# A four-phase graph-and-FFN kernel: head update moved behind the first gate block, one more Newton step, last statistics moved ahead of a phase border

### Which function is being tuned?

```python
x = x + _L0_gnn_ref(_layernorm(x), src, dst, W, att)      # attention, 4 heads
x = x + _L0_ffn_ref(_layernorm(x)[None], ...)[0]          # experts + shared MLP
x = x + _L1_gnn_ref(_layernorm(x), edge_index, ...)       # two graph convolutions
x = x + _L1_ffn_ref(_layernorm(x)[None], ...)[0]          # routed FFN

# _L0_ffn_ref
gates = softmax(x @ gW + gb)
topv, topi = top_k(gates, 2)
topw = softmax(topv)
sel = take_along_axis(experts_mlp(x, ...), topi)          # 3 layers, relu
return shared_mlp(x, ...) + sum(sel * topw)

# _layernorm
return (x - mean(x)) / sqrt(var(x) + 1e-5)
```

### What does the change do?

Three things. In `inverse_root` the Newton step is done four times instead of three. The division of the heads, their addition to X, the statistics and the inverse root of batch LAST_DATA stand after `gates(0)`, `gated(0)`, `combine(0)`, and the statistics and root of batch 0, instead of before them, and so directly ahead of the loop. The statistics of the last batch (U - 1) are taken at the end of the expert phase instead of at the start of the convolution phase, where a drain now signals `eps_set`.

```diff
@@ inverse_root, in moe_phase @@
                     v.drain()
-                    for _ in range(3):
+                    for _ in range(4):
                         v.scalar_tensor_tensor(out=square[:, :], in0=root[:, :], scalar=-0.5, in1=root[:, :], op0=ALU.mult, op1=ALU.mult)
                         v.drain()
                         v.tensor_tensor(out=square[:, :], in0=square[:, :], in1=half[:, :], op=ALU.mult)
@@ VectorE, in moe_phase @@
                 normalize_batch(v, X, H, MV, rstd, 0, h_ready, t_ready, dve, True)
                 normalize_batch(v, X, H, MV, rstd, 1, h_ready, t_ready, dve, False)
-
-                head_shares(v, k)
-                add_heads(v, k, LAST_DATA)
-                batch_stats(v, X, st, mv, MV, LAST_DATA)
-                inverse_root(rstd, LAST_DATA)
                 gates(0)
                 gated(0)
                 combine(0)
                 batch_stats(v, X, st, mv, MV, 0)
                 inverse_root(k.rstd, 0)
+
+                head_shares(v, k)
+                add_heads(v, k, LAST_DATA)
+                batch_stats(v, X, st, mv, MV, LAST_DATA)
+                inverse_root(rstd, LAST_DATA)
                 with dve.Fori(2, U) as i:
                     normalize_batch(v, X, H, MV, rstd, i, h_ready, t_ready, dve, False)
                     gates(i - 1)
@@ end of VectorE's part of moe_phase @@
                 combine(U - 1)
+                batch_stats(v, X, st, mv, MV, U - 1)
@@ start of VectorE's part of convolutions_phase @@
                 v.memset(eps[:, :], EPS)
-                batch_stats(v, X, st, mv, k.MV, U - 1)
-                v.nop().then_inc(eps_set, 1)
+                v.drain().then_inc(eps_set, 1)
```

### What does the profiler show before the change?

One profiled execution on the slowest core, in us unless ns is written; L12 is line 12 of the kernel. 1 busy time (PEld: TensorE's weight loads), 2 busy tenths in 40 slices (PEclk: granted clock), 3 DMA queues, 4 the chain that ended last, 5 costly groups with the idle time before them and its releaser, 6 DMA issues. The chain is left out here.

```text
span 1853.3 us, 35846 instructions
## 1 busy us (share of the span) xinstructions
PE 1632.6 (88%) x11947; PEld 1401.9 (76%) x11947; DVE 1074.3 (58%) x1931; ACT 1096.8 (59%) x2005; POOL 71.0 (4%) x93
## 2 busy tenths in 40 slices
PE   5777777599999999988999899999999999994496
PEld 5666666599999999985666699987777887773364
DVE  5599888489999999984454312223322122667611
ACT  1387777688888888873334456556665555652121
POOL 2000000000000000000000100000000000011312
PEclk9887788699999999998999899999999999997698
DMA  7325555164040304003000244445554444564200
GB/s 196 88 68 152 169 153 165 57 153 115 15 99 15 99 15 99 1 1 83 1 0 1 73 117 104 118 108 131 133 136 118 118 103 118 149 177 121 63 15 21
DMA packets 130997, 169.98 MB, mean 92 GB/s; under 512 B 13820, under 2 KB 122530, under 8 KB 130879
## 3 DMA queue, kind: packets, MB, share of 16 engines
q1 hardware_dynamic: 120096, 155.59, 32.0%
q0 software_dynamic: 6368, 9.36, 2.1%
q10 hardware_dynamic: 4414, 3.47, 0.8%
HBM read 114.57 MB, written 53.76 MB: 91 GB/s over the span
## 5 line engine op out<-in xcount | busy, mean ns | idle before, releaser
L1567 PE MATMUL ps_sets<-arena,kinds 125*125 125x195 bf16 x2500 | 448.9, 247 | 31.9 <-DVE kinds L1499 30.9
L1463 ACT ACTIVATE kinds<-ed_rows,es_mask 125x625 bf16<-125x625 f32 x500 | 365.2, 808 | 61.8 <-PE ps_sets L1573 31.4
L1573 PE MATMUL ps_sets<-arena,kinds 125*125 125x195 bf16 x2300 | 398.5, 249 | 0.0
L1567 PEld LDWEIGHTS ps_sets<-arena,kinds 125*125 125x125 bf16 x2500 | 343.7, 137 | 38.8 <-DVE kinds L1499 38.3
L2436 ACT ACTIVATE onewide<-ring 125x625 fp32r (+1 forms) x375 | 256.9, 721 | 194.1 <-PE oneps L2205 190.8
L1573 PEld LDWEIGHTS ps_sets<-arena,kinds 125*125 125x125 bf16 x2300 | 309.6, 135 | 0.0
L2205 PE MATMUL oneps<-oneparts_b,onewide 125*125 125x512 f32 x1250 | 293.0, 395 | 0.0
L2205 PEld LDWEIGHTS oneps<-oneparts_b,onewide 125*125 125x125 f32 x1250 | 231.2, 186 | 59.6 <-DVE onefull L2304 2.5
L1494 DVE TENSOR_TENSOR kinds<-kinds,blk 125x2500 bf16<-125x2500 bf16 x120 | 182.4, 1520 | 37.3 <-ACT kinds L1463 32.1
L811 PE MATMUL ps_hist<-X 128*125 128x125 bf16 x1250 | 125.1, 260 | 58.2 <-DVE X L727 55.6
L1499 DVE TENSOR_TENSOR kinds<-blk,kinds 125x2500 bf16<-125x2500 bf16 (+1 forms) x110 | 167.6, 1523 | 8.2
(11 more groups left out here) (371 smaller groups left out, 2084.1 us busy)
## 6 DMA issues: line engine op xcount, KB each, us to landing
ring<-counts SPq DMA_DIRECT2D x50, 683.6 KB
ring<-countsT SPq DMA_DIRECT2D x50, 683.6 KB
countsT<-tr SPq DMA_DIRECT2D x25, 683.6 KB
blk<-counts SPq DMA_DIRECT2D x20, 546.9 KB
counts<-blk SPq DMA_DIRECT2D x3, 3418.0 KB
counts<-blk_odd SPq DMA_DIRECT2D x2, 3418.0 KB
ed_rows<-ed_dram SPq DMA_DIRECT2D x16, 273.4 KB
ring<-counts SPq DMA_DIRECT2D x50, 79.3 KB
```

Source lines behind the costliest of these rows:

```text
L1463: a.activation(kinds[:, slots(m)[0] + s, 0, :], ed_b[:, h, :], ACT.Relu, scale=MASK_SCALE, bias=k.es_mask[:, t0 + s, h:h + 1]).then_inc(ma ...
L1567: t_.matmul(out[0], kind[0], z[0], start=(t == 0), stop=False)
L1573: last = t_.matmul(out[1], kind[1], z[1], start=False, stop=(t == T - 1))
```

### What were the times without the change?

| what | us |
|---|---|
| median of 3 runs | 1855.03 |
| lowest and highest | 1852.27, 1855.11 |
| the profiled execution | 1855.03 |
| its span | 1853.3 |
| busy: TensorE | 1632.6 (88%) |
| busy: VectorE | 1074.3 (58%) |
| busy: ScalarE | 1096.8 (59%) |
| expert phase, first VectorE instruction to last add to X | 832.88 to 1036.69 |
| statistics of the last batch, in the convolution phase | 1040.54 to 1043.04 |

### Faster or slower?

Change in run time: +0.8%.

The changed kernel takes 1871.2 us (median of 4, 1863.04 to 1871.77), the kernel before 1854.75 us in the same comparison (median of 4): +16.4 us, ratio 1.008 with a 95% interval of 1.0063 to 1.0096, that is +11.7 to +17.8 us. The profiled execution of the changed kernel is one of its quicker ones (1866.18 us, span 1864.5 us), so its total is 11.2 us above the profiled execution of before and not 16.4. The four executions compared lie high among the 13 on record for the changed kernel, whose median is 1868.97 us, 14.2 us above the kernel before.

What follows compares the result with a forecast made beforehand. VectorE, ending last between an add to X and the next gate logits, was taken to bound the expert loop. Block 9.7 + Newton steps 2.9 + clock 3.0 = 15.6 us, 1855.0 to about 1870.6; predicted 1870.5 us, range 1866 to 1874.

Steps and rivals of the forecast that it cites:

- The block, forecast at 9.7 us, one for one: Expert phase, ahead of the loop: the moved VectorE block delays batch 1's gate logits by its full 9.7 us.
- Nothing gained at the head: Head of expert phase: block was hidden, VectorE 1.7 us early for first logits from TensorE; removing it there gains nothing.
- The strongest way to the other side: Expert phase: freed head moves batch 0 up 9.7 us, clock holds, statistics hide; about 1855 us; chance of same 0.03.
- Extra Newton steps on the path, 2.9 us: Expert loop: 0.72 us per step, two before first iteration's logits, one each before next two, none counted before last batch.
- The clock, 3 us from some 6 us at half speed: TensorE after the longer stall: clock returns at 0.50 for some 6 us, losing about 3 us of matmul work.
- The statistics at the border, 0: Expert-to-convolution border: last statistics only change sides, as ScalarE waited for them there too; 0 us.

### Why was the prediction right: the loss is VectorE work on the one path where VectorE ends last?

**The main cause.** The changed kernel is 16.4 us slower (1871.2 against 1854.75 us), for the most part because the head block of batch 3 (division of its attention heads, their addition to X, statistics and inverse root) now stands between batch 0's last addition to X and batch 1's gate logits. ScalarE waits for these logits in program order, and TensorE can't run far past it with two PSUM banks. In the traces ScalarE's wait there grew from 1.17 to 12.62 us and the cycle from one batch's last addition to the next from 38.21 to 51.80 us. With the block alone moved that cycle was 49.58 us, 11.4 us longer, and the time +8.8 us (5.9 to 11.9). With everything changed but the block one place earlier, ahead of batch 0's additions, it was 38.92 us and the time that of the kernel before (1854.49 against 1854.64 us). So it is not that the work was delayed, nor that anybody needed batch 3 sooner; it is which gap it falls into.

**The block, forecast at 9.7 us, one for one.** Right: with the block alone moved, still with three Newton steps, ScalarE's wait grew by 9.69 us (10.86 less 1.17).

**Nothing gained at the head.** The forecast was that taking the block out of its old place, where it was hidden in a wait for TensorE, frees nothing. No run contradicts it, though two traces alone would have suggested otherwise: the head of the phase took 50.62 us before and 48.67 us after. The short head came up with the block in its old place too (48.18 us with only the Newton step added), and the long one with the block gone from there (50.53 us with the block ahead of the additions, 50.82 us in the control with the loop iteration written out). Its two forms go with the DMA of the expert biases and with the clock: in the five traces with a head of 50.5 to 50.9 us ScalarE waited 5.15 to 5.69 us for the last bias, in the four with 48.2 to 48.7 us it waited 4.23 to 4.80 us, and in the kernel before the next 8 matmuls, most of them at 0.50, took 4.00 us, in the changed kernel 2.76 us. With one trace per kernel, how often each form comes in each kernel stays open, and so does a share of some 2 us in the totals. The strongest way to the other side, that the freed head gives the 9.7 us back, did not happen in any run.

**Extra Newton steps on the path, 2.9 us.** Two steps were counted ahead of the logits of batch 1, one each ahead of the next two and none ahead of the last. The stages agree: the cycles of batches 2 and 3 grew by 0.72 and 0.71 us, that of batch 4 by nothing, and with only the fourth step added the first three cycles grew by 0.72, 0.73 and 0.73 us. The total time does not: with that step alone the kernel took 1854.74 us against 1854.64 us, and the interval, -2.0 to +1.5 us, ends below the 2.1 us of its cycles. With all changes and the block one place earlier the cycles and the border grew by 2.8 us, and the interval ends at +2.4 us. Where this comes back is open. The single executions of the kernel before spread over 7 us (1851.38 to 1858.44 us, 27 of them), and of the two traces the one with the step alone had the short head, the other the long one. "Minimize op *count*, not sems" is how the Trainium skill puts the general case for chained VectorE operations (page "VectorE: DVE Perf Modes", section "Rules for kernel authors"). The traces agree as far as they go: a Newton step is three instructions on 5 columns with a start every 0.24 us, three times 0.24 being the 0.72 us paid.

**The clock, 3 us from some 6 us at half speed.** The mechanism was right, the size too large: the 6 us were read behind the idle time at the border to the convolutions, and here the clock stood at 0.50 for 4.3 us after TensorE started again. The 24 matmuls took 8.71 instead of 6.58 us: 2.1 us. Each time the loss is half of the time spent at 0.50 after the restart: 2.13 of 4.3 us, 2.65 of 5.4 us in the control with TensorE's loop iteration written out, 1.68 of 3.4 us with the block alone moved, and 1.69 of 3.4 us where 26 extra matmuls filled most of the stall. In this last run TensorE started again at 1.00 with matmuls as fast as in the kernel before (3 in the first 0.80 us, against 2 in the kernels that start again at 0.50) and slowed only when the clock fell 1.1 us later (4 in 1 us), so the clock and not the restart makes them slow. That filling the stall saves the loss was not shown: 50 extra matmuls outlasted the stall, and with 26 the clock fell all the same. The Trainium skill, page "TensorE: Matmul & The Clock Gate", section "Terms", counts the penalty as the throttled time times the share of pulses withheld, half of it at this level. Taken over the throttled time behind the restart that is what was measured; taken over all of it, 13.7 us with the 9.4 us inside the stall, it would give 6.9 us, and the 2.1 us measured decide.

**The statistics at the border, 0.** They were taken to change sides only, since ScalarE waited for them there too. As a time nothing shows: moved alone they gave 1854.43 against 1854.64 us, interval -2.8 to +1.9 us. The stage was 0.2 us longer in the changed kernel's trace and 0.6 us in the mean of all traces. The reason holds only in part. With the statistics moved, ScalarE no longer waits for them but for VectorE's first drain of the new phase, behind a gap of 3.87 us for which the profile names no cause; before, the gap (3.85 us) came first and the statistics behind it. The two add up on either side.

**The sum.** 15.6 us were forecast. The trace of the changed kernel has 13.6 for batch 1 (9.7 for the block, 1.4 for two Newton steps, 2.1 for the clock and 0.3 that go with an idle time of 0.41 us inside the moved block), 1.4 for batches 2 and 3 and 0.2 at the border, 15.2 us. The medians of four differ by 16.4 us (11.7 to 17.8), the median of all 13 executions of the changed kernel lies 14.2 us above. That the forecast of 1870.5 us came so close to the 1871.2 us measured is partly luck: the clock term was 0.9 us too large and made up for small terms that were left out, and the four executions compared were slower than most. The totals of the single changes (+8.8, +0.1 and -0.2 us) add up to less than the whole. Their stages do not: 11.4 for the move, 2.1 for the fourth step, 0.6 at the border, and 0.7 for the step inside the moved block make 14.8 us. Why the totals of the parts fall short is open.

### What carries over to other kernels?

An engine that is 58% busy over the span can be the last one in on one short path of every batch. Before work is moved on it, read for each gap in its order which engine ends last there; the same 10 us were free in a gap where VectorE waited for TensorE and cost 13 us in the next one. A move by one step is cheap to try in both directions. And where executions scatter more than an effect, compare the stage's own length in the traces instead of the totals, with a third trace to see what the stage does on its own.

### What did the runs show of the hardware?

With 26 extra matmuls in the stall, the granted clock fell from 1.00 to 0.50 behind an idle time of only 1.94 us. TensorE had gone through 10 us of the extra matmuls (224 columns) back to back and 2.27 us of the regular ones before, and the clock fell about 1.1 us after TensorE had started again. In the kernel before, an idle time of 0.30 us in the same place left it at 1.00. The head of the kernel before shows the same once more: TensorE was idle for 1.99 us at 1.00, started again at 845.57, and the clock fell some 0.6 us later (windows of the kernel before):

```profile
843.60:845.57 1.97, 0.00 (x0) 0.00 (x1) 1.67 (x11) 0.57 (x2) 0.00 (x0) 1.00 1.12 228
845.57:847.50 1.93, 1.93 (x5) 1.37 (x6) 1.33 (x9) 0.35 (x1) 0.00 (x0) 0.65 1.11 223
```

A stall need not be long to cost clock, and the cost (1.7 us behind the stall of 1.94 us) need not begin in the stall.
